# Statistics by halves on VectorE, and the leaky step of the logits on ScalarE

**Trace summary.** The page is one execution under the profiler, slowest core; times in us unless marked ns, Lnnn a source line. Parts: engine busy times, 40 slices in busy tenths (PEclk is TensorE's granted clock), DMA queues, the critical chain, the costliest instruction groups (busy, mean ns, idle before and its releaser), DMA issues.

```text
span 197.2 us, 4454 instructions
## 1 busy us (share of the span) xinstructions
PE 171.1 (87%) x1013; PEld 123.7 (63%) x1013; DVE 174.2 (88%) x1032; ACT 162.6 (82%) x587; POOL 142.9 (72%) x243
## 2 busy tenths in 40 slices
PE   2758999999999999999999999999999999999400
PEld 1325777667776667766776667766667667777200
DVE  1754589999999999999999999999999999987871
ACT  0624888999999999999999999999999999999621
POOL 4268646788888888888888888888888888876222
PEclk9999999999999999999999999999999999999955
DMA  4697766777798766666666665666631121121113
GB/s 122 149 239 207 200 190 173 222 179 216 199 257 230 199 178 173 171 177 174 170 167 173 186 183 157 178 173 188 174 105 55 53 60 46 31 81 58 55 53 106
DMA packets 70074, 30.11 MB, mean 153 GB/s; under 512 B 20000, under 2 KB 70048, under 8 KB 70048
## 3 DMA queue, kind: packets, MB, share of 16 engines
q1 hardware_dynamic: 68752, 29.44, 54.0%
q10 hardware_dynamic: 1296, 0.40, 1.0%
HBM read 21.43 MB, written 8.39 MB: 151 GB/s over the span
## 4 chain that ended last, share of the span: by engine, by line
DVE 62%; issue 12%; POOL 10%; ACT 8%; SPq 2%; DMA 2%; PE 2%; DVEq 1%; ACTq 0%; POOLq 0%
DVE z_ps L383 13%; DVE stats L399 11%; DVE e_junk L302 10%; DVE r L393 8%; DVE own_ps L406 5%; POOL o L238 4%; DVE own_ps L302 4%; ACT y L516 3%; ACT lnv L508 3%; DMA adj<-in_adj 2%; DVE own_ps L356 2%; DVE var L344 2%; DVE own_ps L363 2%; POOL u L230 1%; SPq L164 1%
## 5 line engine op out<-in xcount | busy, mean ns | idle before, releaser
L238 POOL TENSOR_SCALAR o<-r,rstd,nmr 128x128 f32<-128x128 f32 x96 | 41.9, 451 | 9.7 <-DVE nmr L376 9.7
L575 PEld LDWEIGHTS sx_ps<-pT,x 128*128 128x128 f32 x256 | 31.6, 191 | 18.1 <-issue 18.0
L600 PE MATMUL z_ps<-W3c,y 128*128 128x128 f32 x256 | 37.0, 288 | 6.1 <-ACT y L488 6.0
L230 POOL TENSOR_TENSOR u<-x,b_bc 128x512 f32<-128x512 f32 x32 | 40.9, 1277 | 0.0
L594 PEld LDWEIGHTS z_ps<-Wc,sx 128*128 128x128 f32 x256 | 33.6, 192 | 11.1 <-issue 10.3
L600 PEld LDWEIGHTS z_ps<-W3c,y 128*128 128x128 f32 x256 | 31.0, 191 | 12.7 <-ACT y L488 12.4
L383 DVE SCALAR_TENSOR_TENSOR z_ps<-z_ps,rstd,g_bc 128x128 f32<-128x128 f32 x128 | 36.3, 352 | 1.2
L211 POOL TENSOR_TENSOR prob<-prob,probinv 128x256 f32<-128x256 f32 x32 | 19.6, 613 | 24.0 <-DVE probinv L333 24.0
L302 DVE CUSTOM_DVE_ANT_0 e_junk<-xe,own_ps 128x128 f32<-128x128 f32 x128 | 33.5, 302 | 1.9 <-DMA xe<-in_x 1.9
L496 ACT ACTIVATE sq_junk<-z_ps 128x128 f32<-128x128 f32 x128 | 33.7, 278 | 1.6 <-PE z_ps L600 1.4
L575 PE MATMUL sx_ps<-pT,x 128*128 128x128 f32 x256 | 33.8, 275 | 0.9 <-ACT pT L469 0.9
(11 more groups left out here) (66 smaller groups left out, 251.0 us busy)
## 6 DMA issues: line engine op xcount, KB each, us to landing
xe<-in_x SPq DMA_DIRECT2D x64, 128.0 KB, 3.1
x<-in_x SPq DMA_DIRECT2D x32, 256.0 KB, 3.4
out<-o SPq DMA_DIRECT2D x32, 256.0 KB, 2.3
adj<-in_adj SPq DMA_DIRECT2D x64, 64.0 KB, 2.7
W_sb<-in_L_gnn_W ACTq DMA_DIRECT2D x3, 64.0 KB, 2.8
W_sb<-in_L_gnn_W SPq DMA_DIRECT2D x1, 64.0 KB, 2.4
b_bc<-in_L_gnn_b ACTq DMA_DIRECT2D x1, 64.0 KB, 3.7
b_bc<-in_L_gnn_ln_b ACTq DMA_DIRECT2D x1, 64.0 KB, 4.1
```

The source lines that it names most:

```text
L230: pool.tensor_tensor(u[g % 4][:, :, :], xt[g % RING][:, :, :], each_tile(b_bc), ALU.add).then_inc(u_made, 1)
L238: last = pool.tensor_scalar(o[g % RING][:, s, :], r[g % 4][:, s, :], rstd[(g + 1) % 4][:, 1, s:s + 1], nmr[g % 4][:, s:s + 1], op0=ALU.mul ...
L575: last = T.matmul(sx_ps[:, s * P:(s + 1) * P], xt[g % RING][:, s, :], pT[g % 2][:, s, :, :].rearrange("p t i -> p (t i)"), start=True, sto ...
L600: last = T.matmul(z_ps[g % 3][:, s, :], y2[g % 2][:, s * P:(s + 1) * P], W3c[:, :], start=False, stop=s == TG - 1)
```

**Timings so far.**

| what | value |
|---|---|
| median of 3 runs | 199.11 us (198.85 to 199.28) |
| the profiled execution, and its span | 199.04 us, 197.2 us |
| VectorE (DVE) busy in the span | 174.2 us, 88% |
| TensorE (PE) | 171.1 us, 87% |
| ScalarE (ACT) | 162.6 us, 82% |
| GpSimd (POOL) | 142.9 us, 72% |
| leaky step of the logits, L311 and L316, mean of one | 152 and 144 ns |
| GpSimd's three tiles of output (L238), one | 451 ns |
| GpSimd's sum of x and bias (L230), one | 1277 ns |

**Reference program.**

```python
def _L0_gnn_ref(h, adj, W, a, ln_g, ln_b, W1, b1, W2, b2, W3, b3, k):   # k = 64
    Wh = h @ W                                   # h: (8, 2048, 128)
    Whc = Wh.reshape(B, C, k, Fd)
    e = leaky(jnp.squeeze(Whc @ a, -1), 0.2)
    blocks = ...                                 # the 64x64 diagonal blocks of adj
    scores = jax.nn.softmax(blocks * e[..., :, None], axis=-1)
    out = jnp.einsum('bcij,bcjf->bcif', scores, Whc)
    y = leaky(out @ W1 + b1, 0.01)
    y = leaky(y @ W2 + b2, 0.01)
    y = y @ W3 + b3
    z = y + out
    z = (z - mu) / jnp.sqrt(var + EPS) * ln_g + ln_b      # over the 128 features
    return z.reshape(B, N, Fd)
x = _layernorm(x + _L0_gnn_ref(...), axis=-1)
```

**Change tried.** The logit sums go to SBUF (`e_x`) and no longer to PSUM. The two VectorE steps of the leaky function become one Prelu on ScalarE. The logit sums stand one by one between other steps of VectorE. Scaling (t), the sum r, the statistics and their aggregates each run as two halves of two tiles, with a semaphore count for each half. The maxima come before the exponential sums. The rings of r, rstd and nmr grow from 4 to 8 buffers. The order of the steps of a round changes on GpSimd, ScalarE and TensorE too.

```diff
+def wait_half(eng, sem, g, half):
+    eng.wait_ge(sem, 2 * g + half + 1)
...
-        e_low = [sb(f"e_low{i}", [P, TG]) for i in range(2)]
+        e_x = [sb(f"e_x{i}", [P, TG]) for i in range(2)]
-        rstd = [sb(f"rstd{i}", [P, 2, TG]) for i in range(4)]
-        nmr = [sb(f"nmr{i}", [P, TG]) for i in range(4)]
+        rstd = [sb(f"rstd{i}", [P, 2, TG]) for i in range(RING)]
+        nmr = [sb(f"nmr{i}", [P, TG]) for i in range(RING)]
-        r = [sb(f"r{i}", [P, TG, F]) for i in range(4)]
+        r = [sb(f"r{i}", [P, TG, F]) for i in range(RING)]
...
 GpSimd:
             for n in range(FIRST, LAST):
-                shifted_scores(n + 2)
+                normalised(n - 4)
+                scores(n + 3)
                 if n == -1:
                     third_bias()
-                normalised(n - 4)
-                if n == 0:
+                shifted_scores(n + 3)
+                if n == 1:
                     pool.wait_ge(b_loaded, 32)
-                residual(n)
-                scores(n + 3)
+                residual(n - 1)
                 probabilities(n + 2)
 VectorE:
-            def e_sums(g, tiles):
+            def e_sums(g, s):
                 if real(g):
                     wait_dma(dve, xe_loaded, g, 2)
-                    for s in tiles:
-                        last = V.tensor_tensor_reduce(out=e_junk[:, s, :], in0=xe[g % RING][:, s, :], in1=wa_ps,
-                                                      scale=1.0, scalar=0.0, op0=ALU.mult, op1=ALU.add,
-                                                      accum_out=e_ps[g % 2][:, s:s + 1])
-                    if TG - 1 in tiles:
-                        last.then_inc(e_summed, 1)
-
-            def low_e(g):
-                if real(g):
-                    wait(dve, e_summed, g)
-                    V.tensor_scalar(e_low[g % 2][:, :], e_ps[g % 2], SLOPE_E, None, op0=ALU.mult).then_inc(e_lowered, 1)
-
-            def leaky_e(g):
-                if real(g):
-                    wait(dve, e_lowered, g)
-                    V.tensor_tensor(e_lk[g % 2][:, :], e_ps[g % 2], e_low[g % 2][:, :], ALU.max).then_inc(e_made, 1)
+                    tile = V.tensor_tensor_reduce(out=e_junk[:, s, :], in0=xe[g % RING][:, s, :], in1=wa_ps,
+                                                  scale=1.0, scalar=0.0, op0=ALU.mult, op1=ALU.add,
+                                                  accum_out=e_x[g % 2][:, s:s + 1])
+                    if s == TG - 1:
+                        tile.then_inc(e_summed, 1)
...
-            def scaled_z(g):
+            def scaled_z(g, half):
                 if real(g):
                     wait(dve, rstd_made, g)
-                    for s in range(TG):
+                    for s in range(2 * half, 2 * half + 2):
...
+            def r_sum(g, half):
+                if real(g):
+                    tiles = slice(2 * half, 2 * half + 2)
+                    wait_half(dve, t_made, g, half)
                     wait(dve, u_made, g)
-                    wait(dve, o_pool_made, g - 4)
-                    wait(dve, o_act_made, g - 4)
-                    V.tensor_tensor(r[g % 4][:, :, :], z_ps[g % 3][:, :, :], u[g % 4][:, :, :], ALU.add).then_inc(r_made, 1)
+                    wait(dve, o_pool_made, g - RING)
+                    wait(dve, o_act_made, g - RING)
+                    V.tensor_tensor(r[g % RING][:, tiles, :], z_ps[g % 3][:, tiles, :], u[g % 4][:, tiles, :],
+                                    ALU.add).then_inc(r_made, 1)
...
             for n in range(FIRST, LAST):
                 first_variance(n - 1)
                 second_variance(n - 2)
+                maxima(n + 3)
                 exp_sums(n + 2)
-                maxima(n + 3)
                 newton_1(n - 1)
+                e_sums(n + 4, 0)
                 inverses(n + 2)
                 newton_2(n - 1)
-                e_sums(n + 4, (0, 1))
+                e_sums(n + 4, 1)
+                e_sums(n + 4, 2)
                 newton_3(n - 1)
+                e_sums(n + 4, 3)
                 if n == 1:
                     dve.wait_ge(b_loaded, 32)
-                scaled_z(n - 1)
-                e_sums(n + 4, (2, 3))
-                r_sum(n - 1)
+                scaled_z(n - 1, 0)
+                scaled_z(n - 1, 1)
+                r_sum(n - 1, 0)
+                r_sum(n - 1, 1)
+                statistics(n - 1, 0)
+                statistics(n - 1, 1)
+                mean_variance(n - 1, 0)
                 mean_times_rstd(n - 2)
-                low_e(n + 4)
-                statistics(n - 1)
-                leaky_e(n + 4)
-                mean_variance(n - 1)
+                mean_variance(n - 1, 1)
 ScalarE:
+            def leaky_e(g):
+                if real(g):
+                    wait(act, e_summed, g)
+                    wait(act, scaled, g - 2)
+                    S.activation(e_lk[g % 2][:, :], e_x[g % 2][:, :], ACT.Prelu, alpha=SLOPE_E).then_inc(e_made, 1)
...
             for n in range(FIRST, LAST):
+                hidden_2(n - 1)
+                normalised(n - 4)
+                sx_copy(n)
+                if n == -1:
+                    third_bias()
+                exponentials(n + 2)
                 if n == -2:
...
-                if n == -1:
-                    third_bias()
-                hidden_2(n - 1)
-                sx_copy(n)
-                normalised(n - 4)
-                exponentials(n + 2)
+                leaky_e(n + 3)
                 squares(n - 1)
                 hidden_1(n)
+                prob_copy(n + 1)
                 first_log(n - 1)
-                prob_copy(n + 1)
                 second_log(n - 2)
                 root(n - 1)
 TensorE:
             for n in range(1, LAST):
                 z_of_sx(n)
                 layer_2(n)
                 attend(n + 1)
                 z_of_y2(n)
+                layer_1(n + 1)
                 turn(n + 2)
-                layer_1(n + 1)
```

More of the change, by code:

```diff
@@ L100, in program @@
         small = lambda at, n: [own_ps[:, at + n * i:at + n * (i + 1)] for i in range(2)]
-        e_ps = small(128, TG)
         stat_ps = small(144, 4 * TG)
@@ L119, in program @@
         stored = [sem(f"stored{i}") for i in range(RING)]
-        e_summed, e_lowered, e_made = sem("e_summed"), sem("e_lowered"), sem("e_made")
+        e_summed, e_made = sem("e_summed"), sem("e_made")
         scaled, max_made, shifted, exp_made = sem("scaled"), sem("max_made"), sem("shifted"), sem("exp_made")
@@ L237, in normalised @@
                     for s in range(TG - 1):
-                        last = pool.tensor_scalar(o[g % RING][:, s, :], r[g % 4][:, s, :],
-                                                  rstd[(g + 1) % 4][:, 1, s:s + 1], nmr[g % 4][:, s:s + 1],
+                        last = pool.tensor_scalar(o[g % RING][:, s, :], r[g % RING][:, s, :],
+                                                  rstd[(g + 1) % RING][:, 1, s:s + 1], nmr[g % RING][:, s:s + 1],
                                                   op0=ALU.mult, op1=ALU.add)
@@ L342, in second_variance @@
                 if real(g):
-                    wait(dve, mv_made, g)
+                    wait(dve, mv_made, g, 2)
                     V.tensor_scalar(var2[g % 2][:, :], stat(g + 1, 1)[:, 1, :], EPS, None,
@@ L354, in newton_1 @@
                     wait(dve, var1_copied, min(g, GROUPS - 1))
-                    wait(dve, mv_made, g - 1)
+                    wait(dve, mv_made, g - 1, 2)
                     V.scalar_tensor_tensor(pair(half_ps[g % 2])[:, k, :], stat(g, 1)[:, k, :], EPS,
@@ L369, in newton_3 @@
                     wait(dve, corr_made, g)
-                    V.scalar_tensor_tensor(rstd[g % 4][:, k, :], pair(corr_ps[g % 2])[:, k, :], 1.5,
+                    V.scalar_tensor_tensor(rstd[g % RING][:, k, :], pair(corr_ps[g % 2])[:, k, :], 1.5,
                                            y0[g % 2][:, k, :], op0=ALU.add, op1=ALU.mult).then_inc(rstd_made, 1)
@@ L375, in mean_times_rstd @@
                     wait(dve, rstd_made, g + 1)
-                    V.scalar_tensor_tensor(nmr[g % 4][:, :], stat(g + 1, 0)[:, 1, :], -1.0, rstd[(g + 1) % 4][:, 1, :],
+                    V.scalar_tensor_tensor(nmr[g % RING][:, :], stat(g + 1, 0)[:, 1, :], -1.0, rstd[(g + 1) % RING][:, 1, :],
                                            op0=ALU.mult, op1=ALU.mult).then_inc(nmr_made, 1)
-            def scaled_z(g):
+            def scaled_z(g, half):
                 if real(g):
                     wait(dve, rstd_made, g)
-                    for s in range(TG):
+                    for s in range(2 * half, 2 * half + 2):
@@ L383, in scaled_z @@
                         last = V.scalar_tensor_tensor(z_ps[g % 3][:, s, :], z_ps[g % 3][:, s, :],
-                                                      rstd[g % 4][:, 0, s:s + 1], g_bc[:, :], op0=ALU.mult, op1=ALU.mult)
+                                                      rstd[g % RING][:, 0, s:s + 1], g_bc[:, :], op0=ALU.mult, op1=ALU.mult)
```

(36 more changed lines are left out.)

**After the run.** Faster: a run takes 3.4% less time than it did.

The changed kernel takes 192.09 us (191.99 to 193.13) beside 199.18 us before: a ratio of 0.9663, with a 95% interval of 0.9642 to 0.9683. That is 7.1 us off, twice the 3.5 us that were forecast, and 1.2 us under the lower end of the range.

What follows compares the result with a forecast made beforehand. VectorE was taken to bound the steady loop at 5.30 us a group. A new limit of about 5.17 us saves 0.13 us in 29 groups, 3.8 us, less 0.3 us at the start: 195.6 us, between 193.3 and 198.6.

Steps and rivals of the forecast that it cites:

- VectorE holds the round before, and filled gaps free it: Steady loop: VectorE bounds the 5.30 us group; filling gaps between its dependent steps brings it to about 5.0 us.
- The two leaky steps were nearly free on VectorE, 0.03 us: VectorE's two small leaky-logit steps stood in existing gaps, so removing them counts for only about 0.03 us.
- ScalarE and TensorE take over at about 5.17 us: Steady loop after VectorE's gain: these engines become the limit at about 5.17 us, saving 0.13 us in 29 groups.
- ScalarE was put at 5.10 to 5.20 us: ScalarE per group: 5.30 less 0.23 us idle plus 0.13 us net gives 5.20 at worst, 5.10 if packed better.
- TensorE at 5.09 us: TensorE's work per group was put at 5.09 us, with 0.20 us more lost to the second activation.
- The start gives back 0.3 us: At the kernel's start, ScalarE's logits stand behind weight loads, costing 0.3 us of the 3.8 us gain.
- GpSimd waits for the maxima inside its own round, which grows to 5.40 us, as the way to a slower kernel: Rival on GpSimd: waiting for maxima of its just-made scores, its round reaches 5.40 us, about 202 us; slower had chance 0.12.

**Why the prediction was wrong in size.**

**The main cause of the gain.** A group of rows takes 5.02 us instead of 5.30 us. That holds for 26 of the 31 rounds between the first and the last group and gives 7.2 us. It is not the move of the leaky step to ScalarE: with that step left on VectorE, its first result in PSUM, and everything else as changed, the kernel took 191.28 us. It is two reorderings that only work together. VectorE's new order, with independent sums in the gaps between dependent steps and halves in place of wholes, gave 196.97 us alone, because GpSimd and VectorE then held one another at 5.21 us a round (GpSimd's work without a gap, the maxima, the inverses). The new orders of the other engines with the maxima first gave 208.04 us alone, because the maxima then waited for scores whose logits came too late. The traces show why the two need one another: in the changed kernel the logits are made early in VectorE's round, the scores end 0.25 us ahead of the maxima, and both loops are open. Not taken apart are the logit sums in SBUF, the longer rings and, but for one swap on ScalarE, the single orders of the other engines; with the copy of sx put back ahead of the output tile, and nothing else, the kernel took 194.58 us. The share of the rest is open.

**VectorE holds the round before, and filled gaps free it: right.** VectorE's new order alone shortened the round to 5.21 us. The expected gaps went: 0.25 us behind the third Newton step became 0.08 us to the next useful sum, and 0.89 us from statistics to aggregate became 0.78. VectorE ended at 4.89 us of work (19.49 of 20.00 us in a round of 5.02), where about 5.0 had been forecast. Its 0.13 us of idle time is a wait for ScalarE: the exponential sums end at 101.69 us, and the first Newton step starts at 101.81, 0.03 us after ScalarE's first guess of the root ends.

**The two leaky steps were nearly free on VectorE, 0.03 us: right for the old order.** With the two steps moved to ScalarE and every order kept, VectorE took 1.62 us from the sum r to the aggregate instead of 1.67 us. In the new order they are not free: back on VectorE, with the first result in PSUM, they raised its busy time from 19.49 to 20.00 us in 20 us, about 0.13 us a round. The round stayed at 5.02 us because another loop held it.

**ScalarE and TensorE take over at about 5.17 us: this is the step that failed.** The engines were right. Their time was not, and the step added up each engine's own work where a loop between them sets the round: 5.02 us from one activation of the second hidden layer on ScalarE, over TensorE's z and ScalarE's squares, to the next. ScalarE was put at 5.10 to 5.20 us by taking away only the 0.23 us that the profile lists as idle before the second logarithm. Three more waits stood in its row of the kernel before. The listing shows none of them: in ScalarE's row an instruction usually starts some 0.1 us before its predecessor's listed end, and a wait shorter than that leaves no gap. The squares below start at 101.47, before the exponentials' listed end at 101.51, and had waited all the same. The timeline of the kernel before, ScalarE with those it waits for:

```profile
100.27 1.16 PE L600 MATMUL z_ps<-W3c,y 128*128 128x128 f32 x8 [0.20 <-ACT y L488]
...
100.44 0.61 POOL L224 TENSOR_TENSOR score<-score,smax 128x256 f32<-128x256 f32 x1
...
101.09 0.42 ACT L462 ACTIVATE prob<-score 128x256 f32<-128x256 f32 x1
...
101.47 0.28 ACT L496 ACTIVATE sq_junk<-z_ps 128x128 f32<-128x128 f32 x1
...
101.49 1.02 PE L582 MATMUL y_ps<-sx,WW 128*128 128x512 f32 x2
...
102.55 0.69 ACT L482 ACTIVATE y<-y_ps,b_sb 128x512 f32<-128x512 f32 x1
```

The exponentials start 0.04 us after GpSimd's shift ends (101.05), the squares 0.04 us after TensorE's z ends (101.43), the first activation 0.04 us after its layer ends (102.51). After the change the distances concerned are shorter by 0.10, 0.07 and 0.06 us (0.49 to 0.39 behind the output tile, 0.38 to 0.31 behind the exponentials, 1.08 to 1.02 over the squares). So the estimate of ScalarE's own need is the old round less the listed wait and these three, plus 0.10 us for the Prelu: 5.30 - 0.23 - 0.23 + 0.10 = 4.94 us. That ScalarE's own work did not hold the round is shown with the Prelu taken off it (the kernel of 191.28 us): the round stayed at 5.02 us, and the loop's distances, 0.74, 1.20 and 3.09 us, at those of the changed kernel. In the sum, 0.13 us in 29 groups (3.8 us) stood for what measured 0.28 us in 26 (7.2 us).

**TensorE at 5.09 us: too high as well.** It was read as 19.20 of 20.00 us busy in rounds of 5.30 us, and the same matmuls fit into rounds of 5.02 us. TensorE was busy all of that time, and still less work on it gained nothing: with the 32 matmuls of the third bias left out the kernel took 191.94 us, the same. How far below 5.02 us its own need lies is not shown.

**The start gives back 0.3 us: mis-sized.** It gave back 1.02 us, of which 0.82 us went away when the leaky step stood on VectorE again, as it then no longer waited behind the weights in ScalarE's list. The end, which the sum left out, gained 0.59 us.

**GpSimd waits for the maxima inside its own round, which grows to 5.40 us, as the way to a slower kernel: it did not come about, but the danger was real in another form.** GpSimd waits 0.73 us a round for the maxima after the change, but its round is 5.02 us and not 5.40. The slower times came where the change was made in part: 209.77 us with the Prelu alone, 208.04 us with the new orders of GpSimd, ScalarE and TensorE and the maxima first alone.

**What to carry to other kernels.**

Where several engines run one another's results in a fixed order, an edit is worth what its whole loop is worth: trace the loop from producer to consumer and back, in start-to-start distances, and look at the next loop below it before adding up gains. To find an engine's own need, do not stop at its listed idle time: in these traces an instruction that started some 0.04 us after the end of the other engine's instruction that it needs was waiting, though its row showed no gap. Before crediting a step that moved, leave it where it was within the new order. Here that kernel was the faster one, by 0.8 us, once a clash with GpSimd over SBUF was out of the way.

**What the runs showed of the hardware that was not expected.**

A VectorE instruction of 128x4 from SBUF to SBUF took 0.57 us instead of 0.16 us when it started 0.07 us after a GpSimd product over SBUF, and ended 0.02 us after that product. Once, early in the same run, it started 0.26 us into the product (32.99 against 32.73), took 0.38 us and ended 0.03 us after it. With its result in PSUM it started 0.10 us into the product and took 0.15 us, and the kernel 191.28 instead of 195.43 us. The Trainium skill, page "SBUF — State Buffer", section "Who interferes with whom", states that a `tensor_scalar` can enter a mode that uses the port pair shared with GpSimd, and: "Whoever issues first gets the shared pair for the whole instruction". The trace agrees with that rule: the wait ends with GpSimd's instruction, even for four elements a partition. It does not show the mode itself.

Reading the accumulator of the logit sums took 82 ns with its target in SBUF (the changed kernel) and 142 ns with it in PSUM (the kernel before).
